# Values' projection moved from the first stage's tiles to the start of attention, in a one-core transformer layer

## Chip, cores and metric

The kernel runs on one core of a Trainium2 chip. The metric is device time of one execution in microseconds (us); the kernel before takes 2412.17 us as the median of three runs. Engines: TensorE (PE, its weight loads PEld), VectorE (DVE), ScalarE (ACT), GpSimd (POOL), and SyncE (SP), which issues all DMAs of the parts shown here.

## What is computed

One layer on x of 4096 rows by 256, in fp32. The reference, cut:

```python
def attn(x):                       # 16 heads of 16
    q, k, v = (split_heads(x @ w + b) for w, b in ((w_q, b_q), (w_k, b_k), (w_v, b_v)))
    scores = einsum('bhsd,bhtd->bhst', q, k) / 4
    p = softmax(where(causal, -inf, scores))
    return einsum('bhst,bhtd->bhsd', p, v) @ w_o + b_o
x = x + layernorm(attn(layernorm(x)))
x = x + layernorm(ffn(layernorm(x)))   # gated, hidden 1024, ternary weights
```

## The kernel before

It has three blocks of instructions, `project`, `attend` and `feed_forward`; each engine has its own program in a block, and the next block's programs follow where all engines have come to the end of the last one.

**`project`, the first stage,** goes through x in 8 tiles of 512 rows. Per tile, VectorE normalises the rows (`norm`: statistics, a square root by ScalarE, four multiplications), TensorE transposes them (`turn`, line 293), and ScalarE and VectorE copy one half each of the transposed rows to `xT` (`copy_left`, line 205, and `copy_right`, line 254). TensorE then makes q and k in four banks (line 304, 16 instructions, since an fp32 matmul is two). ScalarE rounds each bank to `hi` with its bias (line 212), VectorE makes the remainder `lo` (line 261), and SyncE stores both: eight small DMAs into head 0's stacks (line 179) and two of 1 MB to DRAM (line 182). Last, TensorE projects values (line 314, again 16 instructions, four blocks of 128 rows) and VectorE adds b_v and lays them in `v_all` (line 270), which GpSimd has filled with ones (line 195).

The order on TensorE is: q and k of tile t, `turn` of t + 1, V of t. On VectorE: the four `lo` of t, `copy_right` of t + 1, V's adds of t, `norm` of t + 2. On SyncE: load of tile t + 2's rows (line 168, into one of two buffers), wait for the last `lo` of t, the ten stores of t. `hi` and `lo` have two buffers, freed by those stores.

**`attend`** takes 16 heads one after the other. A head needs the row maxima of its scores first. For head 0 they are made ahead of everything, as `FIRST_UNITS`: 105 units, 101 of them before the transposing of the maxima ("turn", line 834). A unit is a matmul of up to 512 columns on 64 rows of the array into one of three side banks (`side`, line 827) and a reduce by VectorE (`use`, lines 691 and 696). SyncE then lays the maxima in `row_max` (line 544), and the head's products start (line 883). For the later heads, the maxima are spread among the products of the head before. ScalarE makes the exponentials (line 664), GpSimd masks the diagonal blocks (line 631), TensorE multiplies by `v_all` (line 852).

**`feed_forward`** comes after head 15 and is TensorE's alone in its bounds.

Of the kernel before, what the change touches and what calls it, by code (L numbers as in the profile page):

```python
# [105 lines left out]
def project(nc, io, qk_d, v_all, ident, causal, stacks, qk_stored, v_done):  # L106


    with ExitStack() as ctx:
# [8 lines left out]
        xT = sb("xT", [P, 2, KD, TOK])  # L118
        wqk = sb("wqk", [P, KD, 2 * D])
        wv = sb("wv", [P, KD, D])  # L120
        bqk = sb("bqk", [P, 2 * KD])
        bv = sb("bv", [P, D])
# [12 lines left out]
        v_made = sem("v_made")  # L135
        PIECES = -(-V_COLUMNS // TOK)
        M = 2 * KD
        VP = CB // 2
        BT, BQ, BV = 0, 2, 6
        LINKS = 3  # L140
        NW = 7
# [6 lines left out]
        QK_CR, V_CR = M, VP  # L148

        with nc.Block() as block:  # L150

            @block.sync
            def _(sp):

                for t in range(2):
                    sp.dma_start(xin[:, t], x_v[t]).then_inc(x_loaded[t], 16)
                sp.dma_start(ident[:], io["ident"]).then_inc(ident_loaded, 16)
                sp.dma_start(wqk[:, :, 0:D], io["w_q"].rearrange("(k p) n -> p k n", p=P)).then_inc(w_loaded, 16)
                sp.dma_start(wqk[:, :, D:2 * D], io["w_k"].rearrange("(k p) n -> p k n", p=P)).then_inc(w_loaded, 16)
                sp.dma_start(wv[:], io["w_v"].rearrange("(k p) n -> p k n", p=P)).then_inc(w_loaded, 16)  # L160
                sp.dma_start(bqk[:, 0:KD], io["b_q"]).then_inc(w_loaded, 16)
                sp.dma_start(bqk[:, KD:M], io["b_k"]).then_inc(w_loaded, 16)
                sp.dma_start(bv[:], io["b_v"]).then_inc(w_loaded, 16)
                sp.dma_start(causal[:], io["causal"]).then_inc(w_loaded, 16)

                def load(t, u):
                    hold(sp, normed, t - 1, passed)
                    sp.dma_start(xin[:, u], x_v[bass.ds(t, 1)].rearrange("a p c d -> (a p) c d")
                                 ).then_inc(x_loaded[u], 16)

                def tile(t):
                    u = t % 2
                    if t + 2 < NT:
                        load(t + 2, u)
                    hold(sp, lo_done, t * M + M + QK_CR, passed)
                    for quad in range(len(PART_Q)):
                        to = slice(quad * DK, (quad + 1) * DK)
                        for st, part, m in zip(stacks[0], (PART_Q[quad], PART_K[quad]), (0, KD)):
                            sp.dma_start(st[to, t * TOK:(t + 1) * TOK].bitcast(F32),
                                         (hi, lo)[part][0:DK, u, m].bitcast(F32)).then_inc(qk_stored[u], 16)  # L180
                    for part, src in ((0, hi), (1, lo)):
                        sp.dma_start(qk_v[part, :, :, t * TOK:(t + 1) * TOK],
                                     src[:, u].bitcast(F32)).then_inc(qk_stored[u], 16)
                for t in range(NT):
                    tile(t)
# [12 lines left out]
            def _(act):  # L198
# [4 lines left out]
                def copy_left(t, u):  # L203
                    act.wait_ge(xT_made, t + 1)
                    nc.scalar.activation(xT[:, u, 0], ps[:, BT], ACT.Copy).then_inc(xT_left, 1)

                def tile(pair, u, left):
# [6 lines left out]
                    if left >= 1:  # L214
                        copy_left(t + 1, 1 - u)
# [4 lines left out]
                copy_left(0, 0)  # L220
                sqrt(1)
                act.wait_ge(w_loaded, 16 * NW)
                tiles_in_pairs(act, tile)

            @block.vector
            def _(dve):
                dve.sem_inc(lo_done, QK_CR)
                dve.sem_inc(v_done, V_CR)
                v_rows = v_all[:, 0:H * HV].rearrange("p (h x) -> p h x", x=HV)
# [22 lines left out]
                def copy_right(t, u):  # L252
                    dve.wait_ge(xT_made, t + 1)
                    nc.vector.tensor_copy(xT[:, u, 1], ps[:, BT + 1]).then_inc(xT_right, 1)

                def tile(pair, u, left):
# [7 lines left out]
                    if left >= 1:  # L264
                        copy_right(t + 1, 1 - u)
                    for b in range(VP):
                        dve.wait_ge(v_made, t * VP + b + 1)
                        for c in range(2):
                            at = (t * CB + 2 * b + c) * VW
                            last_v = nc.vector.tensor_tensor(  # L270
                                v_rows[:, :, at:at + DK],
                                ps[:, BV + b, c * D:(c + 1) * D].rearrange("p (h e) -> p h e", e=DK),
                                bv[:].rearrange("p (h e) -> p h e", e=DK), ALU.add)
                        last_v.then_inc(v_done, 1)
# [4 lines left out]
                copy_right(0, 0)  # L279
# [7 lines left out]
            def _(pe):  # L287
# [9 lines left out]
                def tile(pair, u, left):  # L297
# [3 lines left out]
                    for m in range(M):  # L301
                        pe.wait_ge(lo_done, t * M + m + 1)
                        for k in range(KD):
                            mm = nc.tensor.matmul(ps[:, BQ + m], wqk[:, k, m * P:(m + 1) * P], xT[:, u, k],
# [4 lines left out]
                    for b in range(VP):  # L309
                        pe.wait_ge(v_done, t * VP + b + 1)  # L310
                        for c in range(2):
                            at = (2 * b + c) * P
                            for k in range(KD):
                                mm = nc.tensor.matmul(ps[:, BV + b, c * D:(c + 1) * D], xT[:, u, k, at:at + P],
                                                      wv[:, k], start=(k == 0), stop=(k == KD - 1))
                        mm.then_inc(v_made, 1)
# [4 lines left out]
                tiles_in_pairs(pe, tile)  # L321
# [44 lines left out]
N_PROBS = 12  # L366

# [112 lines left out]
def attend(nc, io, qk_d, v_all, attn_d, den_d, raw_d, weights, consts, front, exact, ident, causal, stacks,  # L480
           values_sb, stored, qk_stored, v_done, opening, ps):
# [5 lines left out]
    with ExitStack() as ctx:  # L487
# [14 lines left out]
        

# [30 lines left out]
        with nc.Block() as block:  # L534

            @block.sync
            def _(sp):
# [81 lines left out]
            def _(pool):  # L619
# [17 lines left out]
                for group in range(2):  # L637
                    chain.link(pool.memset(ones[group * HP:group * HP + 2].bitcast(F32), 1.0))
                heads_written_out(head)

            @block.scalar
            def _(act):
# [7 lines left out]
                def head(h, u):  # L650
                    for g in range(NQ):
                        for i, c in enumerate(ORDER):
                            n = g * CB + i
                            c0 = first_column(*tile_of(g, c)[1:])
                            if i == 0:
# [4 lines left out]
                                for turned in range(CB):  # L660
                                    if g == CB * (NT - turned) + 1:
# [4 lines left out]
                                                 ACT.Exp, scale=SCALE).then_inc(probs_made, 1)  # L666
                heads_written_out(head)
# [149 lines left out]
            def _(pe):  # L817
# [19 lines left out]
                def values(h, u, g):  # L837

                    if g == 0:
                        if h == 0:  # L840
                            pe.wait_ge(v_done, NT * CB // 2 + CB // 2)
# [81 lines left out]

                pe.wait_ge(part_cleared, 1)
# [4 lines left out]
                for n, unit in enumerate(FIRST_UNITS):  # L929
# [471 lines left out]
def build(nc, io):  # L1401

    with ExitStack() as ctx:
# [9 lines left out]
        with nc.sbuf_tensor("q_stack0", [P, S], F32R) as q_stack0:  # L1413
# [3 lines left out]
        k_stack0, q_stack1, k_stack1 = (ctx.enter_context(nc.sbuf_tensor(n, [P, S], F32R))  # L1417
                                        for n in ("k_stack0", "q_stack1", "k_stack1"))
# [5 lines left out]
        qk_stored, v_done = [sem(f"qk_stored{u}") for u in range(2)], sem("v_done")  # L1424
        v_place = ctx.enter_context(ExitStack())
        v_all = v_place.enter_context(nc.sbuf_tensor("v_all", [P, V_COLUMNS], F32))
        project(nc, io, qk_d, v_all, ident, causal, stacks, qk_stored, v_done)
# [5 lines left out]
        for n, (k, w) in FFN_SHAPES.items():  # L1433
            if n != LATE_WEIGHT:
# [5 lines left out]
               values_sb, stored, qk_stored, v_done, opening, ps)  # L1440
# [46 lines left out]
```

## Time and profile before

| | us |
|---|---|
| median of three runs (lowest, highest) | 2412.17 (2410.88, 2412.65) |
| profiled execution: time / span of its instructions | 2409.9 / 2408.2 |
| TensorE busy / VectorE / ScalarE / GpSimd | 2368.2 / 1908.0 / 1416.3 / 160.8 |
| mean granted TensorE clock | 0.982 of full speed |

A profile is of one execution, and its span runs from the first to the last instruction. Busy time doesn't say what sets the end: that is read per stretch, from which wait ends last. The granted clock is in parts of 2.4 GHz, so 0.50 is 1.2 GHz. In a timeline, merged rows have a start, the time until the last of them ends, and how many they are; in brackets stands how long the engine was idle before and what released it.

### The profile page before, as it was taken

To read this page: it belongs to the slowest core of one execution; us is meant where nothing else is said; L and a number is where in the kernel's file an instruction comes from. 1 tells how busy PE (TensorE), PEld (TensorE's weight loads), DVE (VectorE), ACT (ScalarE), POOL (GpSimd) and SP (SyncE) were. 2 spreads that over 40 slices of the span, in tenths; PEclk is the share of its full clock that TensorE was granted. 3 is DMA by queue.
4 is the path that set the end of the run, shared out by engine and by line. 5 is a ranking of instruction groups with operands and counts; after the bars stand their busy time and mean duration, and the time that the engine had idled before them with its cause. 6 is when DMAs were issued, how large, how long until landed. Compare 5 with 4: busy or idle time off the path is not lost. (4 is left out here: it accounts for less than half of the span.)

```text
span 2408.2 us, 41994 instructions
## 1 busy us (share of the span) xinstructions
PE 2368.2 (98%) x15170; PEld 1375.5 (57%) x15170; DVE 1908.0 (79%) x4349; ACT 1416.3 (59%) x2773; POOL 160.8 (7%) x539
## 2 busy tenths in 40 slices
PE   8899999999999999999999999999999999999998
PEld 5544444444444444444444444444588888888887
DVE  6699898898898988988989889898657657556653
ACT  2207777777777777777777777778624323333341
POOL 1000100101101001011010010110100000000000
PEclk9959999999999999999999999999999999999999
DMA  6767314134043141240431413402100011001000
GB/s 189 234 210 198 56 22 76 22 56 76 2 76 54 24 76 21 56 76 1 76 54 24 76 21 56 76 2 103 31 27 27 10 36 36 9 27 36 9 1 19
DMA packets 52478, 137.19 MB, mean 57 GB/s; under 512 B 13312, under 2 KB 28160, under 8 KB 43648
## 3 DMA queue, kind: packets, MB, share of 16 engines
q1 hardware_dynamic: 52272, 134.52, 24.3%
q8 instruction: 121, 1.98, 0.3%
q14 instruction: 85, 0.70, 0.1%
HBM read 72.86 MB, written 36.96 MB: 46 GB/s over the span
## 5 line engine op out<-in xcount | busy, mean ns | idle before, releaser
L691 DVE TENSOR_REDUCE a_part_max<-ps 128x1 f32<-128x512 f32 (+3 forms) x2176 | 1274.1, 637 | 143.2 <-PE ps L827 136.3
L664 ACT ACTIVATE a_probs<-ps 128x512 f32<-128x512 f32 (+3 forms) x2304 | 1112.9, 568 | 454.3 <-PE ps L892 451.6
L827 PE MATMUL ps<-k_stack,q_stack 64*128 64x512 f32 (+3 forms) x2304 | 882.1, 437 | 10.0 <-DMA qk_parts<-p_hi 7.3
L892 PE MATMUL ps<-a_row_max,a_ones 33*128 33x512 f32 (+3 forms) x2304 | 758.3, 401 | 0.0
L883 PE MATMUL ps<-q_stack,k_stack 64*128 64x512 f32 (+3 forms) x2304 | 743.5, 406 | 3.3 <-DMA a_row_max<-a_neg_rows 3.3
L883 PEld LDWEIGHTS ps<-q_stack,k_stack 64*128 64x128 f32 x2304 | 371.9, 186 | 481.0 <-ACT a_probs L664 442.1
L852 PE MATMUL ps<-a_probs,v_all 128*32 128x512 f32 (+2 forms) x4608 | 593.0, 569 | 0.2
L827 PEld LDWEIGHTS ps<-k_stack,q_stack 64*128 64x128 f32 x2304 | 420.9, 190 | 214.9 <-DVE a_part_max L691 151.0
L892 PEld LDWEIGHTS ps<-a_row_max,a_ones 33*128 33x128 f32 x2304 | 408.6, 185 | 20.1 <-issue 6.1
L1300 PE MATMUL ps<-q_stack,ffn_h 128*128 128x512 f32 x1024 | 400.7, 391 | 0.0
L1300 PE MATMUL ps<-k_stack,ffn_h 128*128 128x512 f32 x1024 | 398.7, 389 | 0.0
L631 POOL TENSOR_SCALAR_AFFINE_SELECT a_probs<-a_probs 128x128 f32<-128x128 f32 x512 | 147.9, 295 | 1458.5 <-ACT a_probs L664 1454.5
L1300 PEld LDWEIGHTS ps<-q_stack,ffn_h 128*128 128x128 f32 x1024 | 192.2, 188 | 40.0
L1300 PEld LDWEIGHTS ps<-k_stack,ffn_h 128*128 128x128 f32 x1024 | 192.2, 188 | 39.9
L1121 ACT ACTIVATE f_ring<-ps,ffn_h_s 128x512 f32<-128x512 f32 x128 | 85.1, 687 | 216.6 <-PE ps L1300 216.3
L1210 DVE CAST q_stack<-f_ring 128x512 fp32r<-128x512 f32 x128 | 54.3, 424 | 162.0 <-ACT f_ring L1121 162.0
L852 PEld LDWEIGHTS ps<-a_probs,v_all 128*32 128x32 f32 x4608 | 90.9, 108 | 138.5 <-ACT a_probs L664 89.9
L696 DVE CUSTOM_DVE_ANT_0 ps<-ps,causal 128x128 f32<-128x128 f32 x512 | 142.8, 300 | 0.0
L1241 DVE SCALAR_TENSOR_TENSOR f_ring<-ps,ffn_w_s,f_ring 128x512 f32<-128x512 f32 x64 | 47.5, 750 | 91.6 <-ACT f_ring L1141 53.1
L1211 DVE TENSOR_TENSOR k_stack<-f_ring,q_stack 128x512 fp32r<-128x512 f32 x128 | 88.7, 693 | 4.4
L1300 PE MATMUL ps<-f_xh,ffn_w 128*128 128x512 f32 x224 | 88.4, 395 | 0.0
L1300 PE MATMUL ps<-f_xl,ffn_w 128*128 128x512 f32 x224 | 88.4, 394 | 0.0
(105 smaller groups left out, 1263.9 us busy)
## 6 DMA issues: line engine op xcount, KB each, us to landing
k_stack<-qk_parts SPq DMA_DIRECT2D x120, 128.0 KB, 4.8
q_stack<-qk_parts SPq DMA_DIRECT2D x120, 128.0 KB, 6.0
q_stack<-q_stack SPq DMA_DIRECT2D x30, 512.0 KB, 4.2
k_stack<-k_stack SPq DMA_DIRECT2D x30, 512.0 KB, 6.6
qk_parts<-p_hi SPq DMA_DIRECT2D x8, 1024.0 KB, 4.4
qk_parts<-p_lo SPq DMA_DIRECT2D x8, 1024.0 KB, 7.4
ffn_h<-raw_h SPq DMA_DIRECT2D x2, 4096.0 KB, 15.2
p_xin<-in_x SPq DMA_DIRECT2D x8, 512.0 KB, 8.6
```

The lines of the kernel that those rows point to most:

```text
L631: nc.gpsimd.affine_select(out=cols, in_=cols, compare_op=ALU.is_ge, fill=0.0, base=0, pattern=[[1, P]], channel_multiplier=-1).then_inc(ma ...
L664: nc.scalar.activation(probs[:, n % N_PROBS, c0:TOK], ps[:, PSUM_SCORES + n % N_SCORES, c0:TOK], ACT.Exp, scale=SCALE).then_inc(probs_made, 1)
L691: last = nc.vector.tensor_reduce(part_max[:, sb_, t0 // TOK:t0 // TOK + 1], ps[:, bank, col:col + w - on], AX.X, ALU.max)
L696: last = nc.vector.tensor_tensor_reduce(out=block_, in0=block_, in1=causal[:], scale=1.0, scalar=LOWEST, op0=ALU.add, op1=ALU.max, accum_o ...
L827: mm = nc.tensor.matmul(ps[:, bank, col:col + w], q_st[rows, sb_ * P:(sb_ + 1) * P], k_st[rows, t0:t0 + w], start=True, stop=True)
L852: mm = nc.tensor.matmul(ps[c * Q4:(c + 1) * Q4, PSUM_OUT, c0:TOK], v_all[:, h * HV + kb * VW:h * HV + kb * VW + Q4], probs[:, (g * CB + i) ...
L883: nc.tensor.matmul(ps[:, PSUM_SCORES + n % N_SCORES, c0:TOK], k_st[rows, kb * P:(kb + 1) * P], q_st[rows, j * TOK + c0:(j + 1) * TOK], sta ...
L892: nc.tensor.matmul(ps[:, PSUM_SCORES + n % N_SCORES, c0:TOK], ones[low], row_max[low, half * 2 + j % 2, c0:TOK], start=False, stop=True).t ...
L1121: nc.scalar.activation(ring[:, (FB + n) % N_RING], ps[:, BF + m % NF], ACT.Gelu, scale=scales[:, m:m + 1]).then_inc(gelu_done, 1)
L1210: chain.link(nc.vector.tensor_copy(dst_h, src))
L1211: nc.vector.tensor_tensor(dst_l, src, dst_h.bitcast(F32), ALU.subtract).then_inc(split_done, 1)
L1300: mm = nc.tensor.matmul(ps[:, bank], as_(w[:, k, m * P:(m + 1) * P]), as_(part[:, k]), start=(k == 0 and part is hi), stop=(k == w[:].shap ...
```

## The change

Values' projection leaves `project`. The transposed rows of all tiles are kept in SBUF (`xT_all`, 32 KB a partition, where head 1's two stacks will lie). At the start of `attend`, SyncE loads w_v and b_v into two buffers of the probabilities, TensorE projects eight blocks of 128 rows ahead of head 0's maxima, into the score banks, and one more block behind every third unit of the maxima, 24 in all. ScalarE copies each block to `v_all`, and GpSimd adds the bias there. SyncE's loads of head 1's stacks wait for the last block, ScalarE's first exponential for the last add. The loops over pairs of tiles are written out. The diff, cut:

```diff
@@ project, SyncE
-                sp.dma_start(wv[:], io["w_v"].rearrange("(k p) n -> p k n", p=P)).then_inc(w_loaded, 16)
-                sp.dma_start(bv[:], io["b_v"]).then_inc(w_loaded, 16)
@@ project, ScalarE and VectorE (the copies of both halves)
-                    nc.scalar.activation(xT[:, u, 0], ps[:, BT], ACT.Copy).then_inc(xT_left, 1)
+                    nc.scalar.activation(xT_all[:, t, 0], ps[:, BT], ACT.Copy).then_inc(xT_left, 1)
@@ project, VectorE
-                    for b in range(VP):
-                        dve.wait_ge(v_made, t * VP + b + 1)
-                        for c in range(2):
...
-                        last_v.then_inc(v_done, 1)
...
-                dve.wait_ge(cleared, PIECES)
@@ project, TensorE
-                    for b in range(VP):
-                        pe.wait_ge(v_done, t * VP + b + 1)
...
-                tiles_in_pairs(pe, tile)
+                for t in range(NT):
+                    tile(t // 2, t % 2, min(2, NT - 1 - t))
@@ attend
+V_BANKS, V_AT_ONCE = NB // 2, 8
+        wv = probs[:, N_PROBS - 1].rearrange("p (k n) -> p k n", k=KD)
+        bv = probs[:, N_PROBS - 2, 0:D]
@@ attend, SyncE
                     if h == 0:
+                        sp.wait_ge(v_made, V_BANKS)
                         for at in (1, 0):
                             load_stack(1, at)
...
                 for half in range(2):
                     sp.sem_inc(stored[half], 16 * STORES)
+                sp.dma_start(wv, io["w_v"].rearrange("(k p) n -> p k n", p=P)).then_inc(wv_loaded, 16)
+                sp.dma_start(bv, io["b_v"]).then_inc(wv_loaded, 16)
                 for t in (NT - 2, NT - 1):
                     odd, count = tile_kept(t)
                     sp.wait_ge(qk_stored[odd], count)
@@ attend, GpSimd
+                pool.wait_ge(wv_loaded, 2 * 16)
+                for n in range(V_BANKS):
+                    pool.wait_ge(v_copied, n + 1)
+                    for c in range(2):
+                        last = nc.gpsimd.tensor_tensor(value_columns(n, c), value_columns(n, c),
+                                                       bv.rearrange("p (h e) -> p h e", e=DK), ALU.add)
+                    last.then_inc(v_done, 1)
@@ attend, ScalarE
+                for n in range(V_BANKS):
+                    act.wait_ge(v_made, n + 1)
+                    for c in range(2):
+                        last = nc.scalar.activation(value_columns(n, c),
+                                                    ps[:, PSUM_SCORES + n % N_SCORES, c * D:(c + 1) * D].rearrange(
+                                                        "p (h e) -> p h e", e=DK), ACT.Copy)
+                    last.then_inc(v_copied, 1)
+                act.wait_ge(v_done, V_BANKS)
                 heads_written_out(head)
@@ attend, TensorE
+                def project_values(block):
+                    n, c = block // 2, block % 2
+                    if c == 0:
+                        wait(pe, v_copied, n - (N_SCORES - 1))
+                    for k in range(KD):
+                        mm = nc.tensor.matmul(ps[:, PSUM_SCORES + n % N_SCORES, c * D:(c + 1) * D],
+                                              xT_all[:, block // CB, k, block % CB * P:(block % CB + 1) * P], wv[:, k],
+                                              start=(k == 0), stop=(k == KD - 1))
+                    if c == 1:
+                        mm.then_inc(v_made, 1)
+                pe.wait_ge(wv_loaded, 2 * 16)
+                for block in range(V_AT_ONCE):
+                    project_values(block)
                 pe.wait_ge(part_cleared, 1)
                 pe.wait_ge(constants, 4)
...
                     side(unit, 0, 0, n)
+                    if n % N_SIDE == N_SIDE - 1 and V_AT_ONCE + n // N_SIDE < NB:
+                        project_values(V_AT_ONCE + n // N_SIDE)
                 pe.wait_ge(doubled, 2 * 16)
+                pe.wait_ge(v_copied, V_BANKS)
                 heads_written_out(head)
```

## Rows read from the trace of the kernel before

**Rows 1.** Timeline, 88 to 125 us, all engines: start, us, engine, line.

```profile
93.08 7.03 PE L304 MATMUL p_ps<-p_xT,p_wqk 128*128 128x512 f32 x16
...
100.87 0.75 DVE L261 SCALAR_TENSOR_TENSOR p_lo<-p_ps,p_bqk,p_hi 128x512 fp32r<-128x512 f32 x1 [0.96 <-ACT p_hi L212]
...
108.22 1.80 POOL L635 MEMSET a_row_max<- 128x2048 f32 x1 [97.07 <-POOLq L150]
...
110.89 14.69 PE L827 MATMUL ps<-k_stack,q_stack 64*128 64x512 f32 x25 [7.33 <-DMA qk_parts<-p_hi]
111.76 11.92 DVE L691 TENSOR_REDUCE a_part_max<-ps 128x1 f32<-128x512 f32 x20 [3.11 <-PE ps L827]
```

**Rows 2.** Groups by line and shape, 0 to 120 us: busy us, mean ns, idle before.

```profile
L314 PE MATMUL p_ps<-p_wv,p_xT 128*128 128x256 f32 x128 | 28.9, 379 | 0.0
...
L270 DVE TENSOR_TENSOR v_all<-p_ps,p_bv 128x256 f32<-128x256 f32 x32 | 12.1, 421 | 11.8 <-PE p_ps L314 11.8
```

**Rows 3.** Timeline, 36 to 92 us, VectorE.

```profile
42.73 2.90 DVE L261 SCALAR_TENSOR_TENSOR p_lo<-p_ps,p_bqk,p_hi 128x512 fp32r<-128x512 f32 x4
...
60.80 1.41 DVE L236 BATCH_NORM_STATS2 p_stats<-p_xin 128x6 f32<-128x256 f32 x4 [0.35 <-DMA p_xin<-in_x]
...
64.72 2.06 DVE L261 SCALAR_TENSOR_TENSOR p_lo<-p_ps,p_bqk,p_hi 128x512 fp32r<-128x512 f32 x3
...
67.28 0.75 DVE L261 SCALAR_TENSOR_TENSOR p_lo<-p_ps,p_bqk,p_hi 128x512 fp32r<-128x512 f32 x1 [0.50 <-ACT p_hi L212]
```

**Rows 4.** Timeline, 30 to 112 us, SyncE's DMA issues.

```profile
51.34 0.51 SPq L182 DMA_DIRECT2D qk_parts<-p_lo  x1
51.96 1.04 SPq L168 DMA_DIRECT2D p_xin<-in_x  x1
...
107.31 0.51 SPq L182 DMA_DIRECT2D qk_parts<-p_lo  x1
```

**Rows 5.** DMA view, 50 to 62 us: count, KB each, us from issue to landing.

```profile
qk_parts<-p_lo SPq DMA_DIRECT2D x1, 1024.0 KB, 7.4
p_xin<-in_x SPq DMA_DIRECT2D x1, 512.0 KB, 8.8
```

**Rows 6.** DMA view, 100 to 116 us.

```profile
qk_parts<-p_lo SPq DMA_DIRECT2D x1, 1024.0 KB, 6.5
```

**Rows 7.** Windows of 20 us: PE, PEld, DVE, ACT, POOL busy; clock; DMA share, GB/s.

```profile
100.00:120.00 20.00, 12.67 (x33) 7.33 (x31) 10.80 (x20) 1.97 (x2) 2.40 (x4) 0.71 0.71 211
120.00:140.00 20.00, 19.97 (x36) 9.73 (x35) 20.00 (x50) 0.00 (x0) 0.00 (x0) 0.50 1.09 347
```

**Rows 8.** Timeline, 0 to 36 us, all engines.

```profile
21.58 1.04 PE L293 MATMUL p_ps<-ident,p_xn 128*128 128x128 f32 x8
...
23.16 0.68 DVE L254 COPY p_xT<-p_ps 128x512 f32<-128x512 f32 x1
```

**Rows 9.** DMA view, 9 to 20 us.

```profile
p_xin<-in_x SPq DMA_DIRECT2D x1, 512.0 KB, 3.6
```

**Rows 10.** Timeline, 88 to 182 us, TensorE.

```profile
175.37 1.65 PE L827 MATMUL ps<-k_stack,q_stack 64*128 64x512 f32 x3
180.00 0.76 PE L883 MATMUL ps<-q_stack,k_stack 64*128 64x512 f32 x1 [2.98 <-DMA a_row_max<-a_neg_rows]
```

**Rows 11.** Windows of 0.25 us, 180 to 186 us.

```profile
183.50:183.75 0.25, 0.25 (x4) 0.20 (x2) 0.25 (x2) 0.09 (x2) 0.00 (x0) 0.91 0.53 66
```

**Rows 12.** Windows of 1 us, 1716 to 1740 us.

```profile
1721.00:1722.00 1.00, 0.52 (x2) 0.48 (x3) 0.00 (x0) 0.35 (x1) 0.00 (x0) 1.00 0.19 47
...
1726.00:1727.00 1.00, 1.00 (x5) 0.81 (x4) 0.00 (x0) 0.93 (x2) 0.00 (x0) 0.81 0.61 165
```

**Rows 13.** Groups by line and shape, 200 to 1700 us: TensorE, its weight loads.

```profile
L827 PE MATMUL ps<-k_stack,q_stack 64*128 64x512 f32 x1800 | 732.4, 445 | 1.8 <-DMA k_stack<-k_stack 0.4
...
L827 PEld LDWEIGHTS ps<-k_stack,q_stack 64*128 64x128 f32 x2160 | 383.5, 185 | 173.1 <-DVE a_part_max L691 122.3 <-DVE a_part_max L696 19.4 <-issue 5.6
```

**Rows 14.** The same view, GpSimd.

```profile
L631 POOL TENSOR_SCALAR_AFFINE_SELECT a_probs<-a_probs 128x128 f32<-128x128 f32 x492 | 141.1, 292 | 1448.2 <-ACT a_probs L664 1444.5
```

More of the change, by code:

```diff
@@ L103, in load_pieces, with project @@
         sp.dma_start(dst[HP:P, cols].bitcast(F32), dst[0:HP, cols].bitcast(F32)).then_inc(loaded, 16)
-def project(nc, io, qk_d, v_all, ident, causal, stacks, qk_stored, v_done):
+def project(nc, io, qk_d, v_all, xT_all, ident, causal, stacks, qk_stored):
     with ExitStack() as ctx:
@@ L219, in _ @@
                 sqrt(0)
[L220 removed]
+                copy_left(0)
                 sqrt(1)
                 act.wait_ge(w_loaded, 16 * NW)
[L223 removed]
+                for t in range(NT):
+                    tile(t // 2, t % 2, min(2, NT - 1 - t))
             @block.vector
@@ L308, in tile @@
                         turn(t + 1, 1 - u)
-                    for b in range(VP):
-                        pe.wait_ge(v_done, t * VP + b + 1)
[L311 to L316, printed above, removed]
                 pe.wait_ge(ident_loaded, 16)
@@ L320, in _ @@
                 pe.wait_ge(w_loaded, 16 * NW)
-                tiles_in_pairs(pe, tile)
+                for t in range(NT):
+                    tile(t // 2, t % 2, min(2, NT - 1 - t))
 M_ROWS = Q4 + 1
@@ L501, in attend, with value_columns @@
         seed0, rstd0, step0 = sb("seed0", [P, CB], I32), sb("rstd0", [P, CB]), sb("step0", [P, CB])
+        wv = probs[:, N_PROBS - 1].rearrange("p (k n) -> p k n", k=KD)
+        bv = probs[:, N_PROBS - 2, 0:D]
+        v_rows = v_all[:, 0:H * HV].rearrange("p (h x) -> p h x", x=HV)
+        wv_loaded, v_made, v_copied, v_done = sem("wv_loaded"), sem("v_made"), sem("v_copied"), sem("v_done")
+        def value_columns(n, c):
+            at = (2 * n + c) * VW
+            return v_rows[:, :, at:at + DK]
         raw_moved = sem("raw_moved")
@@ L1416, in build @@
         ctx.enter_context(nc.sbuf_tensor("opening_rest", [P, CB, D], F32))
-        k_stack0, q_stack1, k_stack1 = (ctx.enter_context(nc.sbuf_tensor(n, [P, S], F32R))
-                                        for n in ("k_stack0", "q_stack1", "k_stack1"))
+        k_stack0 = ctx.enter_context(nc.sbuf_tensor("k_stack0", [P, S], F32R))
+        with nc.sbuf_tensor("q_stack1", [P, S], F32R) as q_stack1, nc.sbuf_tensor("k_stack1", [P, S], F32R) as k_stack1:
+            pass
+        xT_all = ctx.enter_context(nc.sbuf_tensor("xT_all", [P, NT, KD, TOK], F32))
         stacks = [(q_stack0, k_stack0), (q_stack1, k_stack1)]
@@ L1423, in build @@
         stored = [sem(f"attention_stored{half}") for half in range(2)]
-        qk_stored, v_done = [sem(f"qk_stored{u}") for u in range(2)], sem("v_done")
+        qk_stored = [sem(f"qk_stored{u}") for u in range(2)]
         v_place = ctx.enter_context(ExitStack())
         v_all = v_place.enter_context(nc.sbuf_tensor("v_all", [P, V_COLUMNS], F32))
-        project(nc, io, qk_d, v_all, ident, causal, stacks, qk_stored, v_done)
+        project(nc, io, qk_d, v_all, xT_all, ident, causal, stacks, qk_stored)
         v_place.close()
```

38 lines of the change are left out of this document (13 added, 25 removed).

## Prediction

> **What bounds the kernel now.** I read the table of 20 us windows first, to see which engine and which clock each stretch has; then the timelines of TensorE, VectorE and SyncE over the first 182 us, the stretches that the diff touches; then the DMA views of three short windows; and last fine windows around each change of the granted clock. The rest of the kernel (attention from 180 us, the feed-forward after it) is not edited and follows in a chain, so what head 0 loses or gains at its start moves the end by as much.
>
> The first stage runs at one tile in 11.2 us, and TensorE is never idle in it: tile 7's query and key matmuls take 7.03 us [rows 1], the transposes of the next tile about 0.9, values' projection 3.5 (the 128 instructions of line 314 are busy for 28.9 us in eight tiles) [rows 2]. A second chain lies right under that one, and it is not TensorE's. Take tile 2: VectorE ends its last `lo` at 45.63 (42.73 + 2.90) [rows 3]; SyncE then issues ten stores, and only behind them, at 51.96, the load of tile 5's rows [rows 4]; that load lands 8.8 us after its issue, behind the two 1 MB stores [rows 5], so at 60.76; VectorE starts tile 5's statistics at 60.80, having waited for this DMA, and tile 4's `lo` instructions stand behind that norm and start at 64.72 [rows 3]. Four of them back to back take 2.90, so tile 4's last `lo` could end at 67.62. It ends at 68.03 (67.28 + 0.75) [rows 3], because the fourth waits for TensorE. So two tiles cost 21.99 us by the chain of stores, load and norm, and 22.40 us by TensorE. The slack of the second chain is 0.4 us in two tiles.
>
> Then comes the gap. The last `lo` ends at 101.62, SyncE issues ten stores until 107.82 [rows 1, 4], and the other engines enter attention only then: GpSimd's first instruction there is at 108.22, TensorE's at 110.89 after 7.33 us idle [rows 1]. The last store lands 6.5 us after its issue at 107.31, at 113.8 [rows 4, 6]. From 110.89 head 0's maxima are VectorE's: 20.00 of 20 us busy, though TensorE has the granted clock 0.50, which is 1.2 GHz [rows 7]; 20 reduces in 11.92 us [rows 1] are one every 0.59 us ((11.92 - 0.69) / 19, with 0.69 for one).
>
> **Part one: what leaves the first stage.** Per tile TensorE loses 16 instructions (3.6 us) and VectorE four adds of 0.42 us [rows 2]. VectorE's adds lie in its wait for the row load, so nothing ends sooner by them. TensorE's 3.6 us would be worth 7 x 1.8 us if it were alone: the next matmuls need VectorE's copy of the transposed rows, which follows the last `lo`; in tile 0 that copy runs from 23.16 to 23.84 while the transposes began at 21.58 [rows 8], so with 0.25 us for the semaphore a tile would take 7.0 + 2.5 = 9.4 us instead of 11.2. But the second chain holds. Tiles 0 and 2 end as now (tile 2's `lo` are back to back already), tile 4 ends at 67.62 (0.4 sooner), tile 6 at 67.62 + 21.99 = 89.6 against 90.4. Odd tiles gain some 1.8 us, but an odd tile's gain goes to the next odd tile's load only, and each waits for the even tile ahead of it. Tile 7 has no norm ahead of its `lo`, so it starts its matmuls 0.85 us after tile 6's last `lo`, at 90.45, against 93.08 now. The stage then ends **2.6 us sooner**, at 99.0. TensorE idles about 2.4 and 2.5 us on each side of every second tile's transposes; if the clock falls there, the matmuls behind it lose some 2 us of these. Bounds: 2.6 us sooner to about level.
>
> **Part two: the gap.** Everything up to the entry into attention moves with the last `lo`: entry at 105.6, last store landed at 111.2. V's projection is issued by the next block, so it can't use the 8 us before the entry, and TensorE, without the last tile's V, now idles from 97.5 on. Worse, w_v and b_v (384 KB) are issued only at 105.7, behind the two 1 MB stores on the same queue. The nearest row is the row load, 512 KB issued 0.62 us behind the last store of its tile and landing at 60.76 where that store landed at 58.7 [rows 4, 5]: 2.0 us for 512 KB, so 1.5 for 384 KB, and w_v is there at 112.7. Bounds: 109.9, with the empty queue's 3.6 us [rows 9] after the second issue, and 115.1, with the full 8.8 us. I take 112.7, as the queue is as full as in the nearest row.
>
> Eight blocks of V then run before the first maximum. A block is 4 instructions of 0.226 us (28.9 / 128) [rows 2], 0.90 us at the full clock and, taken as double, 1.81 at half. The clock has fallen by then: in the 7.33 us idle of now it fell at 108.4 (0.71 over 20 us is 11.6 us at half) [rows 7]. It came back 3.55 us after TensorE resumed at 180.00 [rows 10, 11], and 4.9 us after it resumed at 1721.48 [rows 12]. With r us at half, the run takes 7.24 + r / 2: 9.0 to 9.7 us, I take 9.4; bounds 7.2 (never at half) and 14.5 (always). So maxima start at 112.8 + 9.4 = 122.2, and the first reduce 0.6 us later, at 122.8, where it now starts at 111.76 [rows 1]: **11.0 us later**. VectorE has nothing else to do in that time.
>
> **Part three: 24 blocks among the maxima,** one behind every third unit. VectorE needs 3 x 0.59 = 1.77 us for three units. At the full clock TensorE needs 3 x 0.22 (half of the 0.43 us that one takes at half, (1.65 - 0.79) / 2 [rows 10]) + 0.90 = 1.56 us, so VectorE stays the bound by throughput. By latency it is close. A unit's bank is freed by the reduce three units back. From the start of that reduce pass its own 0.69 us, the third unit's stream (0.22), a block (0.90), the next unit's matmul (0.445) and a weight load with its semaphores (0.185 [rows 13] and about 0.1), together 2.54, until the reduce four units later can start; four reduces take 2.36. The 0.18 us is at most the loss of a period, and half of it if a late period gives the next one a start: 0 to 0.18 x 24 = 4.3 us, I take **2 us**. When the clock falls again behind the last block it costs nothing, since VectorE is the bound at half clock now.
>
> **Part four: costed at nothing.** w_v and b_v leave the first loads, but the first tile's matmuls come behind its norm, transposes and copies in any case; VectorE no longer waits for the clearing of v_all, which is over long before its first `lo`. ScalarE's 32 copies run while it is idle (0.00 us busy from 120 to 140) [rows 7]. SyncE's new wait for the last V, ahead of head 1's loads, stands behind the load of head 0's row maxima, which needs the end of the maxima anyway; the last V block comes 29 units earlier. GpSimd's 32 adds have no row: bounds 0.29 us, the 128x128 select [rows 14], and four times that, 1.2 us, for twice the columns and two inputs. A bank feeds two adds every 3.6 us, so they keep up and end with the blocks near 168, while the first exponential, which waits for them, comes near 194 (the first product, now at 180.00 [rows 10], and 13 more). Uncovered they would cost 32 x 1.2 = 37 us at most.
>
> A rule that speaks against this placing: the Trainium skill, GPSIMD Engine Reference, section Engine selection, has an elementwise two-input operation about twice as slow on GpSimd as on VectorE. No row of this kernel shows that pair; by the rule an add would take an estimated 0.84 us, which lies within the bounds and changes nothing of the sum.
>
> **Sum.** Profiled execution 2409.9 us (span 2408.2 and 1.7 around it) + 11.0 (in which the 2.6 are) + 2 = 2422.9. The median of the runs lies 2.3 us above the profiled execution, so the runs should show about **2424 us**, 0.5% slower. A difference under 0.2%, 4.8 us, can't be told from no change.
>
> **Rivals.**
> *Half clock among the maxima.* TensorE now runs 60 us of maxima at half clock and isn't raised [rows 7]. If it falls to half with V among them, three units and a block take 3 x 0.43 + 1.81 = 3.1 us against VectorE's 1.77, TensorE is the bound, and 24 periods cost 32 us more: 2422.9 - 2 + 32, some 2454 in the runs; for part of the stretch, between. For it: 60 us without a rise. Against: TensorE would then be busy without a break, as in the runs that brought the clock back [rows 11, 12]. Chance 0.17. On the side of this rival stands the Trainium skill, TensorE: Matmul & The Clock Gate, section A second HAM failure mode: small idles between matmul groups that cycle through PSUM banks can make the clock fall and rise again and again. The trace shows no such swing yet, only the one steady level.
>
> *Not slower: the row loads land sooner.* If in the changed first stage the load landed in 6.1 us or less instead of 8.8, the second chain would take (13.2 + 6.1) / 2 = 9.65 us a tile and the stage would end 10.8 us sooner instead of 2.6, which brings the total under +4.8 us. At the floor of 9.4 us it is 12.6 us sooner, and the total 2424 - 10 = 2414, no measurable change. For it: 3.6 us on an empty queue [rows 9]. Against: the same 2 MB of stores lie ahead of it in either kernel. Chance 0.08.
>
> *The gap is filled as meant,* with w_v there early and the clock back at once: V from 109.9 for 7.2 us, first reduce near 117.6, total 2424 - 5 = 2419. Chance 0.10, still slower.
>
> *GpSimd late:* only from 2.4 us an add, twice the upper bound ((194 - 116) / 32); at 3 us it would add 18 us. Chance 0.03.
>
> **How the numbers follow.** Forecast 0.60 (own range 2415 to 2432), half clock 0.17, filled gap 0.10, loads sooner 0.08, GpSimd 0.03; 0.02 is left for something else. The range 2414 to 2446 leaves out the worse half of the half-clock case, and what ends below 2414. Of the chances, faster 0.07 (the loads' case with a luckier gap, and the unforeseen), same 0.10, slower 0.83.
>
> **What would show it.** First stage: last `lo` near 99, VectorE still waiting for the row load ahead of each norm, TensorE idle 2 us around every second tile's transposes. Gap: TensorE idle from about 97.5 to 112.8 and released by w_v's or b_v's DMA, the clock at half when V begins, maxima from about 122. Maxima: clock 1.00 while V lasts, VectorE over 9.5 of 10 us busy. Everything behind shifted by 11 to 14 us and otherwise equal. I am wrong if the first stage's tiles take under 10 us, if w_v lands before 110, or if the clock stands at 0.50 among the V blocks.

## The result, and the profile after

| | us |
|---|---|
| kernel after, median of four runs (lowest, highest) | 2429.74 (2429.26, 2430.58) |
| kernel before, on the same chip, four runs | 2412.41 (2410.88, 2414.25) |
| ratio after / before, 95% interval | 1.0075 [1.0064, 1.0087] |
| profiled execution after: time / span | 2429.47 / 2427.7 |

The change costs 0.75%. The time lies in the forecast's range, 5.7 us above its value. Direction and the mechanism of the gap are as forecast; the sizes of two terms are not, nor is what holds the engines among the maxima. The rows below, of the kernel after, show where the time went; names and columns are those of the rows of before.

VectorE and TensorE, timeline of 88 to 200 us:

```profile
100.61 0.75 DVE L253 SCALAR_TENSOR_TENSOR p_lo<-p_ps,p_bqk,p_hi 128x512 fp32r<-128x512 f32 x1 [0.96 <-ACT p_hi L205]
...
125.93 3.78 DVE L695 TENSOR_REDUCE a_part_max<-ps 128x1 f32<-128x512 f32 x6 [16.96 <-PE ps L831]
```

```profile
92.75 7.11 PE L286 MATMUL p_ps<-xT_all,p_wqk 128*128 128x512 f32 x16 [1.33 <-ACT xT_all L198]
116.14 9.26 PE L934 MATMUL ps<-a_probs,xT_all 128*128 128x256 f32 x32 [16.29 <-DMA a_probs<-in_b_v]
125.33 0.96 PE L831 MATMUL ps<-k_stack,q_stack 64*128 64x512 f32 x3
126.22 1.13 PE L934 MATMUL ps<-a_probs,xT_all 128*128 128x256 f32 x4
127.28 1.09 PE L831 MATMUL ps<-k_stack,q_stack 64*128 64x512 f32 x3
...
198.50 0.76 PE L887 MATMUL ps<-q_stack,k_stack 64*128 64x512 f32 x1 [2.99 <-DMA a_row_max<-a_neg_rows]
```

The first stage's last `lo` ends at 101.36, where it ended at 101.62 [rows 1]: a stage that lost nearly a third of TensorE's work (3.6 of 11.2 us a tile) gained 0.26 us. TensorE then idles 16.29 us, until b_v's DMA lands. The first reduce comes at 125.93 instead of 111.76 [rows 1], 14.17 later, and the first product at 198.50 instead of 180.00 [rows 10], 18.50 later; so the maxima stretched by 4.33. The rest of the 19.6 us between the two profiled executions, 1.1, is no more than single runs of one kernel differ by.

The DMA view of 100 to 118 us (count, KB, us from issue to landing), and SyncE's issues in it, show the wait for b_v: 109.34 + 6.8 = 116.14.

```profile
qk_parts<-p_lo SPq DMA_DIRECT2D x1, 1024.0 KB, 7.4
...
a_probs<-in_w_v SPq DMA_DIRECT2D x1, 256.0 KB, 7.1
a_probs<-in_b_v SPq DMA_DIRECT2D x1, 128.0 KB, 6.8
```

```profile
107.63 0.51 SPq L175 DMA_DIRECT2D qk_parts<-p_lo  x1
108.66 0.63 SPq L588 DMA_DIRECT2D a_probs<-in_w_v  x1
109.34 1.28 SPq L589 DMA_DIRECT2D a_probs<-in_b_v  x1
```

The windows (busy of PE, PEld, DVE, ACT, POOL; clock) show the clock at half when V begins, full from about 120.4, and full as long as V lasts, where the kernel before stood at 0.50 [rows 7]. TensorE is now busier than VectorE.

```profile
119.00:121.00 2.00, 2.00 (x8) 1.65 (x7) 0.00 (x0) 0.67 (x2) 0.19 (x1) 0.65 0.68 139
121.00:123.00 2.00, 2.00 (x11) 1.77 (x10) 0.00 (x0) 0.67 (x2) 1.42 (x3) 1.00 1.27 262
...
140.00:160.00 20.00, 19.87 (x71) 11.84 (x72) 18.92 (x42) 3.33 (x10) 6.67 (x10) 1.00 0.97 315
```

### The profile page after: what moved, and what is told of

Same layout as the page of the kernel before. It is cut to its first block and busy times, and to the rows that moved or that the text cites. A ratio compares the mean times of both kernels' runs of the same rounds, so it can differ in the third digit from the quotient of the medians.

```text
span 2427.7 us, 41938 instructions
## 1 busy us (share of the span) xinstructions
PE 2362.2 (97%) x15170; PEld 1367.6 (56%) x15170; DVE 1897.4 (78%) x4317; ACT 1426.2 (59%) x2805; POOL 183.1 (8%) x571
## 5 line engine op out<-in xcount | busy, mean ns | idle before, releaser
L831 PE MATMUL ps<-k_stack,q_stack 64*128 64x512 f32 (+3 forms) x2304 | 862.4, 426 | 3.5 <-DVE a_part_max L695 0.3
L831 PEld LDWEIGHTS ps<-k_stack,q_stack 64*128 64x128 f32 x2304 | 411.3, 186 | 197.0 <-DVE a_part_max L695 142.4
```

Source lines behind the costliest of these rows:

```text
L831: mm = nc.tensor.matmul(ps[:, bank, col:col + w], q_st[rows, sb_ * P:(sb_ + 1) * P], k_st[rows, t0:t0 + w], start=True, stop=True)
```

## The experiments

Twelve kernels ran, each beside the kernel before on its chip: e1 to e4 on one, e5 to e8, e9 and e10, e11 and e12 on three others. The kernel before took 2410.8 to 2411.7 us on these four (2412.41 beside after), so totals from two chips compare to about 1 us.

| | median, us (runs) | ratio to before [95%] |
|---|---|---|
| e3 V left out | 2410.09 (10) | 0.9997 [0.9988, 1.0007] |
| e1 w_v, b_v early | 2422.33 (4) | 1.0053 [1.0036, 1.0070] |
| e4 TensorE kept busy in the stage | 2430.88 (4) | 1.0084 [1.0067, 1.0101] |
| e6 row load ahead of the stores | 2418.65 (5) | 1.0033 [1.0019, 1.0046] |
| e7 the same in the kernel before | 2411.90 (11) | 1.0001 [0.9992, 1.0010] |
| e2 a block behind every fourth unit | 2435.05 (4) | 1.0103 [1.0086, 1.0120] |
| e5 half a block behind every second | 2428.34 (4) | 1.0071 [1.0056, 1.0087] |
| e8 early, load first, V in the gap | 2452.26 (5) | 1.0169 [1.0155, 1.0182] |
| e9 gap filled, whole blocks (two levels) | 2405.71 (12) | 1.0021 [0.9986, 1.0057] |
| e10 gap filled, halves (two levels) | 2423.19 (4) | none taken |
| e11 gap filled, two blocks ahead | 2405.74 (11) | 0.9977 [0.9968, 0.9986] |
| e12 eight in the gap, eight ahead | 2411.26 (11) | 0.9998 [0.9989, 1.0007] |

**e3: is it all V at its new place?** V's matmuls, copies, adds and the waits for them are left out; the transposed rows are still kept.

```diff
-                for block in range(V_AT_ONCE):
-                    project_values(block)
...
-                    if n % N_SIDE == N_SIDE - 1 and V_AT_ONCE + n // N_SIDE < NB:
-                        project_values(V_AT_ONCE + n // N_SIDE)
```

> Values' projection, its copies and its adds are left out altogether (v_all keeps its ones, so the output is not the reference's); all else is the changed kernel, with its first stage, its written-out loops and its layout. Theory A (the first stage gains next to nothing, and all of the 17 us is what values cost at their new place): 2429.7 - 14.4 - 4.3 = 2411 to 2412.5, level with the kernel before though a fifth of the first stage's matmuls are gone. Theory B (part of the loss lies in the new first stage, the layout or the code of the later heads): over 2414. Theory C (the first stage does gain and the entry hides it): under 2409.

2410.09 us, no change from before. Its last `lo` ends at 101.41, its first reduce starts at 112.13, its first product at 180.36: all within 0.4 us of the kernel before, though this one computes no V at all.

```profile
112.13 11.91 DVE L679 TENSOR_REDUCE a_part_max<-ps 128x1 f32<-128x512 f32 x20 [3.11 <-PE ps L815]
...
180.36 0.76 PE L871 MATMUL ps<-q_stack,k_stack 64*128 64x512 f32 x1 [2.98 <-DMA a_row_max<-a_neg_rows]
```

So the stage without V gains nothing, and V at its new place costs all of the loss.

**e1: the load of w_v and b_v.** They are loaded in the first stage, into SBUF that is free there.

```diff
+                sp.dma_start(wv_all[:], io["w_v"].rearrange("(k p) n -> p k n", p=P)).then_inc(wv_loaded, 16)
+                sp.dma_start(bv_all[:], io["b_v"]).then_inc(wv_loaded, 16)
```

> w_v and b_v are loaded with the first stage's weights, into SBUF that nothing else uses until head 15; all else is the changed kernel. Theory A (VectorE's 14.4 us of extra wait is made of a late load and of eight blocks run ahead of the maxima): values start 0.4 us behind the entry into attention, near 109 instead of 116.1, the eight blocks still take 9.2 us, and the total falls by 7.2 us, to 2422.5. Theory B (the load is not what holds values; something else at the entry is): the total stays at 2429.7.

7.4 us less than after. TensorE's row shows what then holds the run: no DMA, but its own entry into the block (PEq is TensorE's sequencer). V starts 8.10 us sooner than in after.

```profile
108.04 9.13 PE L934 MATMUL ps<-p_wv,xT_all 128*128 128x256 f32 x32 [8.71 <-PEq L147]
```

**e4 and e6: why does the stage gain nothing?** After has lower clocks around some transposes (0.57 at 69 to 73 us), and VectorE waits five times for the row load. In e4 one spare matmul, whose result nobody uses, stands on each side of the transposes; in e6 SyncE issues the load of tile t + 3 ahead of tile t's ten stores.

```diff
@@ e4, TensorE
+                        nc.tensor.matmul(ps[:, BQ + M], wqk[:, k % KD, 0:P], xT_all[:, t, k % KD], start=True, stop=True)
@@ e6, SyncE
-                    if t + 2 < NT:
-                        load(t + 2, u)
+                    if t + 3 < NT:
+                        load(t + 3, 1 - u)
```

> One spare matmul of 512 columns (two instructions, 0.87 us) into an unused bank ahead of each tile's transposes and one behind them, in the changed kernel's first stage. Theory A (the stage lost its forecast 2.6 us to the clock, which fell three times around the transposes): the granted clock stays at 1.00 from 20 to 99 us, the last lo ends 1.5 to 2.5 us sooner than 101.36, and the total falls by as much, to about 2427.7. Theory B (the row loads alone set the stage): the clock may stay up, but the last lo ends within 0.5 us of 101.36.

> The changed kernel with each row load issued one step sooner, ahead of a tile's ten stores instead of behind them (its buffer is free by then); nothing else. Theory A (the first stage is held by the row load that comes behind the stores): VectorE no longer waits for it, tiles take 9.4 to 10 us, the last lo ends 8 to 11 us sooner than 101.36, and the total falls by as much, to 2419 to 2422. Theory B (the clock, or the stores' landing that frees the hi and lo buffers, holds the stage at its 11 us): the last lo stays over 99 and the total over 2427.

In e4 the clock is at 1.00 through the stage, VectorE still waits five times for the row load (19.9 us in all), and the last `lo` ends at 101.80: a clock that stays up doesn't bring the gain. In e6 the last `lo` ends at 89.20, 12.2 sooner (theory A had 8 to 11), and the total falls by 11.1. VectorE's waits of 20 to 102 us (total, times, longest), first in after, then in e6:

```profile
DVE p_stats L228 <- DMA p_xin<-in_x: 18.6, 5, 5.8
```

```profile
DVE p_lo L254 <- ACT p_hi L206: 21.0, 18, 4.7
```

The wait for rows is gone, and VectorE waits for TensorE's results instead. A tile takes 9.31 us in e6, near the 9.4 that the prediction worked out for TensorE alone.

```profile
43.03 7.11 PE L287 MATMUL p_ps<-xT_all,p_wqk 128*128 128x512 f32 x16 [1.34 <-ACT xT_all L199]
...
52.34 7.11 PE L287 MATMUL p_ps<-xT_all,p_wqk 128*128 128x512 f32 x16 [1.34 <-ACT xT_all L199]
```

**e7: the same edit in the kernel before.**

> The same edit in the kernel before, values' projection still in the tiles. Theory A (there TensorE's 11.2 us a tile lie 0.2 us over the loads' chain, so taking the chain away shows TensorE's own): no more than 0.5 us in all, 2410.5 to 2412. Theory B (the loads hold that stage too): 4 us or more sooner.

No change, as TensorE, with V in its tiles, was the bound there: the load's order pays only once V has left.

**e2 and e5: the maxima.** In e2 a block stands behind every fourth unit; in e5 its two accumulating halves stand apart, one behind every second unit.

```diff
@@ e2
+                    if n % 4 == 3 and V_AT_ONCE + n // 4 < NB:
@@ e5
+                    if n % 2 == 1 and V_AT_ONCE * KD + n // 2 < NB * KD:
+                        block, k = divmod(V_AT_ONCE * KD + n // 2, KD)
+                        project_values(block, [k])
```

> The 24 blocks stand behind every fourth unit of the maxima instead of every third; the eight blocks ahead stay. Theory A (each block among the maxima makes VectorE wait, since the path from a freed bank over a block to the next reduce is longer than four reduces): with five reduces to cover it the wait goes, and the total falls by the 4.3 us that the stretch of the maxima got longer, to 2425.4. Theory B (the maxima got longer for another cause, such as the copies of ScalarE or the adds of GpSimd beside them, which stay 24 x 2): the stretch keeps most of its 4.3 us, and the total stays over 2428.

> The changed kernel with its 24 blocks cut in halves of two instructions (0.53 us by the trace of the changed kernel), one behind every second unit of the maxima: as many blocks per unit as in the run behind every fourth, which took 2435, in pieces half as long. Theory A (a whole block of 1.06 us at once is longer than the lead that three banks give TensorE over VectorE, 1.2 us less a weight load and a matmul): the stretch of the maxima loses nearly all of its 4.3 us, and the total is 2425 to 2427. Theory B (TensorE has too little time in all, whatever the pieces): it stays with the run behind every fourth, at 2433 to 2436.

e2 is 5 us slower than after. Theory A missed; the total lies over theory B's 2428, but the cause is not B's: four reduces in a row take 2.48 us, one every 0.60, so copies and adds beside them don't slow VectorE. TensorE's rows show why: the fourth unit waits for a bank, the block stands behind that unit, and VectorE then waits for the unit behind the block. The period is 2.77 us against 4 x 0.59 = 2.36.

```profile
128.44 0.96 PE L831 MATMUL ps<-k_stack,q_stack 64*128 64x512 f32 x3
129.72 0.49 PE L831 MATMUL ps<-k_stack,q_stack 64*128 64x512 f32 x1 [0.32 <-DVE a_part_max L695]
130.14 1.13 PE L934 MATMUL ps<-a_probs,xT_all 128*128 128x256 f32 x4
131.21 0.96 PE L831 MATMUL ps<-k_stack,q_stack 64*128 64x512 f32 x3
...
131.74 2.48 DVE L695 TENSOR_REDUCE a_part_max<-ps 128x1 f32<-128x512 f32 x4 [0.28 <-PE ps L831]
```

In e5 that wait is gone, but TensorE has no idle, and the total is only 1.4 us below after, between what the two theories said. Two units and a half block take TensorE 1.29 us, where two reduces take 1.18. VectorE looks fully busy too, since a reduce lasts 0.69 us, longer than the step from one to the next; but that step is 0.64 us here ((8.34 - 0.69) / 12) instead of 0.59, so it is TensorE that sets it.

```profile
126.06 8.34 DVE L695 TENSOR_REDUCE a_part_max<-ps 128x1 f32<-128x512 f32 x13 [16.56 <-PE ps L831]
...
140.00:160.00 20.00, 20.00 (x65) 9.63 (x65) 20.00 (x43) 2.67 (x8) 5.35 (x8) 1.00 0.95 315
```

**e8: all of it together.** Row load first, w_v early, eight blocks behind the last tile's matmuls in the first stage (VectorE adds the bias), 24 blocks in halves among the maxima, none ahead of them, and the wait for constants moved behind the units.

```diff
@@ project, TensorE, behind the last tile
+                for n in range(4):
+                    for c in range(2):
...
+                    mm.then_inc(v_first, 1)
@@ attend, TensorE
-                for block in range(V_AT_ONCE):
-                    project_values(block)
```

> All of it together, from the changed kernel: row loads ahead of the stores; w_v and b_v loaded early; the eight blocks that ran ahead of the maxima made inside the first stage, behind the last tile's matmuls, with VectorE's adds, in the time in which SyncE issues the last stores; the other 24 in halves behind every second unit; and TensorE's wait for GpSimd's constants moved behind the first units, which don't use them. Theory A: the first stage 8 to 11 us sooner, nothing ahead of the maxima, 2 us less wait for the constants, up to 2 us lost among the maxima: 2399 to 2403, below the kernel before. Theory B (VectorE's stretch takes back what the stage gives, or the clock falls to half among the blocks): over 2410.

The first reduce starts at 100.14, 11.6 us sooner than before, and yet this is the slowest of all. TensorE idles 3.77 us ahead of the first unit, and the clock falls at 100.7. It stays at 0.50, 1.2 GHz, until about 227, though the profile shows TensorE busy without a break up to 212: the prediction's half-clock rival, in another kernel. VectorE, 23 of 40 us busy, waits for it.

```profile
99.57 0.70 PE L853 MATMUL ps<-k_stack,q_stack 64*128 64x512 f32 x2 [3.77 <-DVE a_part_max L822]
...
100.00:102.00 2.00, 2.00 (x6) 0.80 (x4) 1.52 (x3) 0.00 (x0) 1.44 (x4) 0.66 1.03 383
120.00:160.00 40.00, 40.00 (x74) 18.03 (x73) 23.34 (x52) 2.67 (x8) 5.34 (x8) 0.50 0.72 242
```

**e9 and e10: is it the idle?** Twelve blocks instead of eight fill the gap; the other twenty are whole, one behind every third unit, in e9, and cut in halves as in e8 in e10. Against e8:

```diff
-                for n in range(4):
+                for n in range(6):
```

> The row load ahead of the stores and the early w_v and b_v, as in the kernel that put both together; but twelve blocks instead of eight made behind the last tile's matmuls (12 x 0.88 = 10.6 us from 88.7, so to 99.3, where the first unit can start at 99.57), and the other twenty whole, one behind every third unit. Theory A: it was TensorE's idle of 3.77 us ahead of the first unit that let the clock fall; filled, the clock stays at 1.00 among the units, the first reduce starts near 100.2 (11.5 us sooner than in the kernel before), the maxima take 62.1 + 20 x 0.18 = 65.7 us, and the total is 2411 - 11.5 + 3.6 = some 2403 us, 0.3% faster than before. Theory B: the mix of units and blocks is itself too thin for the full clock unless blocks run back to back among the units just ahead of it; then the clock falls to 0.50 soon after 100 all the same, a period of three units and a block takes 0.58 x 3 + 1.8 = 3.5 us and the total is 2403 + 20 x (3.5 - 2.0) = 2430 us or more.

> The kernel that put both together with one edit: twelve blocks instead of eight behind the last tile's matmuls, so that TensorE has no idle of 3.77 us ahead of the first unit; the other twenty stay cut in halves, one behind every second unit. Theory A (the idle let the clock fall): clock 1.00 among the units, two units and a half in 1.29 us, 40 halves in 52 us at 0.11 us over VectorE's 1.18 each; first reduce near 100.2, total 2411 - 11.5 + 4.4 = some 2404 us. Theory B (the mix with halves cannot hold the clock): two units and a half in 2.30 us as before this edit, the blocks end near 100 + 40 x 2.3 = 192 and the total is some 2411 - 11.5 + 40 x 1.12 = 2444 us.

Neither theory holds for every run. In e9 eight runs took 2403.6 to 2405.9 us, with mean clocks of 0.989 to 0.991, and four 2433.7 to 2437.7, with 0.974 to 0.976. In e10 two took 2404.9 and two 2441 and 2446. All runs stand in the two rows of the table; e9's ratio is over its twelve, so it lies above 1 though their median lies below that of before. The profiled execution is of the upper clock in both; TensorE idled 1.88 us ahead of the first unit in e9 (1.87 in e10).

```profile
100.33 0.93 PE L855 MATMUL ps<-k_stack,q_stack 64*128 64x512 f32 x3 [1.88 <-DVE a_part_max L824]
```

**e11 and e12: a dense run ahead of the units.** In e11 two of e9's twenty blocks run as soon as TensorE enters attention; in e12 eight do, behind a gap with only eight blocks (and an idle near e8's). e11 against e9:

```diff
+                for block in range(2 * V_FIRST, V_AT_ONCE):
+                    project_values(block)
                 pe.wait_ge(part_cleared, 1)
```

> The kernel with the filled gap and whole blocks, in which 8 of 12 runs came at 2404 to 2406 us and 4 at 2434 to 2438 with a lower mean clock. One edit: two of the twenty blocks left over run back to back as soon as TensorE enters attention, ahead of its wait for the first unit (18 remain among the units), so that the idle of 1.88 us ahead of the first unit shrinks to the entry alone, some 1.2 us, and 1.8 us of dense work follow. Theory A: whether the clock falls is decided by that short idle on the border; with less of it all runs come at the upper level, 2411 - 9.8 (first reduce near 102.0) + 18 x 0.18 = some 2404 us, none above 2410. Theory B: the mix itself is on the border, whatever stands ahead of it; then a part of the runs, about a third, still come near 2435 us.

> The same, but eight blocks behind the last tile's matmuls (so TensorE idles near 3.8 us from 95.0, as in the kernel that ran all its maxima at half clock) and eight back to back at the entry, as in the changed kernel; sixteen remain among the units. Theory A: a dense run ahead of the units makes the clock hold whatever idle came before, as the eight blocks did in the changed kernel: all runs at one level, blocks from 98.9 to some 106.5 (108 if part of them runs at half clock), first reduce near 107, total 2411 - 5 + 16 x 0.18 = some 2409 us. Theory B: the idle of 3.8 us decides, and the run is too short to undo it: clock 0.50 among the units, 16 periods of 3.5 us instead of 2.0, total near 2409 + 24 = 2433 us in some or all runs.

All 11 runs of each came at one level, 2404.1 to 2409.0 and 2409.3 to 2412.1. TensorE's rows of e11, with an idle of 1.10 ahead of the two blocks, and its window among the units; then e12's run and windows, where the clock falls to half at about 99.0, after 3.28 us idle, and is full again from 102.4, within the run:

```profile
98.51 1.97 PE L958 MATMUL ps<-p_wv,xT_all 128*128 128x256 f32 x8 [1.10 <-PEq L148]
...
120.00:140.00 20.00, 19.33 (x69) 10.92 (x67) 19.14 (x42) 3.33 (x10) 6.71 (x10) 1.00 1.00 335
```

```profile
98.30 8.83 PE L956 MATMUL ps<-p_wv,xT_all 128*128 128x256 f32 x32 [3.28 <-PEq L148]
...
100.00:102.00 2.00, 2.00 (x7) 1.55 (x6) 0.00 (x0) 0.61 (x2) 0.66 (x4) 0.50 1.04 383
102.00:104.00 2.00, 2.00 (x10) 1.73 (x9) 0.00 (x0) 0.34 (x2) 1.34 (x2) 0.89 0.73 270
104.00:106.00 2.00, 2.00 (x11) 1.77 (x10) 0.00 (x0) 0.94 (x4) 1.35 (x2) 1.00 0.62 131
```

e11 is the fastest kernel here whose runs all came at one level: 0.23% faster than before, 24 us faster than after. Its first product starts at 172.59, against 180.00 [rows 10].

## Why the prediction was right, and where its sizes were off

**Which chain holds the first stage: right.** The stage is held by the chain of stores, row load and norm, and e6 shows it: with the load ahead of the stores TensorE sets the pace. **Its gain, 2.6 us, was mis-sized:** it was 0.26. Ends of the last `lo`, in us:

| tile | 0 | 2 | 4 | 6 | 7 |
|---|---|---|---|---|---|
| predicted | 23.25 | 45.63 | 67.62 | 89.6 | 99.0 |
| measured | 24.36 | 46.70 | 68.45 | 92.05 | 101.36 |

Tile 0 ends 1.1 us late, which the prediction set at nothing. Half of it comes ahead of the first matmul, most of that from one small VectorE instruction of 0.59 us that took 0.17 in before; e7, the kernel before with one edit, shows 0.60, and e6 0.17, so this half doesn't need the change. The other half is tile 0's matmuls, 9.32 us instead of 8.77 (8.86 to 9.99 in e1 to e6); why stays open. Tile 4 to tile 6 takes 23.60 instead of 21.99. Between the last `lo` of tile 4 and the load behind its stores lie 7.24 us (68.45 to 75.69), where the prediction took tile 2's 6.33 [rows 3, 4]; one of the small stores took 1.07 us to issue instead of some 0.6. And tile 6's fourth `lo` waited for TensorE, ending 1.0 us later than four in a row would.

The prediction had the clock as what could eat the gain. The clock did fall, and tile 6's matmuls, 8.80 us long with a clock of 0.50 at 83 to 86 us instead of 7.11 at full clock, are what that fourth `lo` waited for, so it had a part in this 1.0 us. But e4, with the clock at 1.00, ends no sooner: there tile 6's four `lo` follow one another, and start 1.6 us later than in after (89.77 instead of 88.16; e4's tile 0 already ends 0.7 us later).

**The gap: right, with its pieces late.** V began at 116.14 instead of 112.8, also beyond the upper bound for the load, 115.1: 2.4 us from the stage, 0.6 from the issue of the last stores, and 0.9 from the last of them, which landed 7.4 us after its issue (6.5 in [rows 6]). b_v gave back 0.4: it landed 1.1 us behind that store instead of the 1.5 taken from the row load. The run took 9.2 us (9.4 predicted). That the load, not the entry, held it is shown by e1.

**The maxima: the mechanism partly, the size not.** The latency through a bank is real (e2). But 0.22 us for a unit and 0.90 for a block were too small: in the mix a unit takes 0.32 and a block 1.06, so a period takes TensorE about 2.0 us instead of 1.56, more than VectorE's 1.77. TensorE, not VectorE, is the bound there, and e5, which has the latency out of the way, gains little. The loss was 4.33 us, not 2; that it equals the forecast's upper bound of 4.3, which was worked out from the latency, is chance. Both prices had been taken from rows in which a matmul stands among its own kind (half of a unit at half clock, 16 instructions of V in a row).

**GpSimd's adds: right.** They take 0.69 us each, within 0.29 to 1.2, and stay hidden (the last ends at 176.0, the first exponential starts at 201.1):

```profile
L632 POOL TENSOR_TENSOR v_all<-v_all,a_probs 128x256 f32<-128x256 f32 x23 | 15.4, 691 | 30.0 <-ACT v_all L666 30.0
```

Beside VectorE's 421 ns for the add of the same shape [rows 2], with one operand in PSUM there, that is 1.6 times as long. The Trainium skill (GPSIMD Engine Reference, section Engine selection) has about twice: the direction agrees, and the measurement decides.

**The rivals.** The half clock among the maxima didn't come in after, but the reason given against it, that TensorE would be busy without a break, doesn't hold: in e8 it was, and stayed at 0.50. The kernel before had shown as much, with 19.97 of 20 us busy at 0.50 [rows 7]. That the rival stayed out was luck, as far as that reason went. What kept after's clock was most likely the run of eight blocks ahead, which the forecast had as a cost only: e12 has such a run and the full clock, e8 the like idle, no run and half the clock (the two differ in the pieces and the chip as well). On the rule named for this rival (the Trainium skill, TensorE: Matmul & The Clock Gate, section A second HAM failure mode: repeated falls and rises), no trace shows such swings among the units while V lasts: the profiled clock fell once and stayed, or didn't fall. In after's first stage, where TensorE idles up to 2.7 us at a time around a tile's transposes, it did fall and rise three times (0.58 at 44 to 52 us, 0.57 at 69 to 73, 0.50 at 83 to 86). The rival of rows landing sooner didn't occur: they landed after 8.5 to 8.8 us, as before. The filled gap came in e1 (2422.3, where 2419 was worked out), with the load early but the clock at half for the first 4 us of V, so that the run took 9.1 us instead of 7.2; its first reduce, at 117.70, came where that rival had it.

**The sum.** By its own terms, 2409.9 + 11.0 + 2 and the 2.3 us from profiled execution to median, the forecast is 2425.2, not 2424, and a tile's 7.0 + 2.5 is 9.5, not 9.4; neither changes what was forecast. Measured, the two terms are 14.17 instead of 11.0 and 4.33 instead of 2. So of the signs that it named, the shift of everything behind by 11 to 14 us was missed, at 18.5.

**Open:** e11 shortened the idle and added dense work in one edit, so which of the two it needs isn't told apart; e12 shows that dense work does without the short idle. e9 and e10, with their two levels, ran on one chip and e11 and e12 on another, so a part of the chip isn't ruled out either. No trace was taken of e9's longer runs; that theirs was the half clock among the units rests on their mean clocks and on the 30 us between the levels.

## What to carry to other kernels

Before work is taken out of a loop, find the chain that holds the loop without it, and loosen that first: here one reordered load (e6) was worth 11 us, and nothing at all as long as the work was still there (e7). Where the next block's programs start only when all engines are through, as here, a hole in an engine's time ahead of that can be filled only from the block that is already running, with operands that are already there (e8 to e12). When price and pace of matmuls in a mix decide, take them from rows of a like mix, not from a run of one kind.

## What the hardware showed that was not expected

A TensorE for which the profile shows no idle can stay at half clock: in e8 it was busy for 40.00 of 40 us at 0.50, and without a break from 99.57 to 212. The same kinds of work, whole or in halves, ran at 1.00 for 40 us and more where blocks had run back to back just ahead of them (after, e5, e11, e12). And e9, whose profiled execution idled 1.88 us ahead of the first unit, took either level, 8 runs to 4, some 30 us apart; a kernel timed in few runs can show either.
